# Engine orders set anew, filter iterations moved between stages, and a residual added by transposes

### What is the reference?

```python
# x (8,1,256,256) images, x_txt (8,128) tokens; D = 256
def tok(o):                       # the image filter, 10 iterations
    u, q = sigmoid(o / 0.5), 0
    for _ in range(10):
        g = conv(u, nabla_w)      # differences along rows and columns
        q = max(q - 0.5 * (g[0] * vf1 + g[1] * vf0), 0)
        Tq = conv(stack([vf1 * q, vf0 * q]), div_w)
        u = sigmoid((o - Tq) / 0.5)
    return (o - Tq) / 0.5
def txt(h):                       # 4 layers, 16 heads of 16, M = 1024
    for p in layers:
        h = layernorm(h + softmax(Q K^T / 4) V @ wc) * g1 + e1
        h = layernorm(h + relu(h @ w1 + b1) @ w2 + b2) * g2 + e2
    return h
h = concatenate([tok(x), txt(emb[x_txt] + positions)], axis=1)   # (8, 384, 256)
h = h + attn(layernorm(h))        # 8 heads, 2 kv heads, window 64, sink
h = h + spikes(relu(layernorm(h) @ W_fc.T)**2 @ W_proj.T)        # 5 steps
```

### Which lines change?

The parts themselves stay, but for one. The order in which TensorE, ScalarE and VectorE go through them is new in every stage. The first and the last text block hold one filter iteration instead of two; fusion steps 1 and 3 hold two instead of one. The last text block has a list of its own (`seam_step`). The carry of a residual into PSUM is issued as transposes (`is_transpose=True`) where it was a matmul with the identity. Below are the numbers of iterations, the loads, the carry, TensorE's text and seam blocks, VectorE's text, seam and first blocks and VectorE's fusion step; the lists of the other stages and of ScalarE are changed in the same way.

```diff
-BLOCK_ITERS = [2, 2, 2, 2, 2, 2, 2, 2, 2, 2, 2, 2, 2, 2, 2, 2]
+BLOCK_ITERS = [1, 2, 2, 2, 2, 2, 2, 2, 2, 2, 2, 2, 2, 2, 2, 1]
 TEXT_ITERS = sum(BLOCK_ITERS)
-FUSE_ITERS = [2, 1, 2, 1, 2, 0, 0, 0]
+FUSE_ITERS = [2, 2, 2, 2, 2, 0, 0, 0]
...
-                        (first_weights if i == 0 else first_ff_out)()
-                    if i == 1 and k < PAIRS - 1:
+                        first_weights()
+                        first_ff_out()
+                    if i == its - 1 and k < PAIRS - 1:
...
-                        mm(bank[:, at:at + P], src[:, c, P * t:P * t + P], ident[:], start=(t + c == 0), stop=False, skip_group_check=True)
+                        mm(bank[:, at:at + P], src[:, c, P * t:P * t + P], ident[:], start=(t + c == 0), stop=False, is_transpose=True, skip_group_check=True)
...
-            def block_step(a, f, it, its):
+            def block_step(a, f, it):
                 carry_attn(f)
                 project_out(f)
                 scores(a, 0)
@@ -686,53 +687,80 @@
                 hold_clock(a)
                 turn_probs(a, 0, 0)
                 ff1(f, 0)
+                ff1(f, 1)
                 turn_probs(a, 0, 1)
-                ff1(f, 1)
                 ff1(f, 2)
                 turn_probs(a, 1, 0)
                 attend(a, 0)
                 scores(a, 1)
-                turn_probs(a, 1, 1)
                 ff1(f, 3)
                 carry_ffn(f)
                 ff2(f, range(0, 1))
+                ff2(f, range(1, 2))
+                turn_probs(a, 1, 1)
+                ff2(f, range(2, 6))
                 attend(a, 1)
+                turn_probs(a, 2, 0)
+                ff2(f, range(6, 7))
+                turn_probs(a, 2, 1)
+                ff2(f, range(7, 8))
+                turn_attn(a + 1)
+                turn_rden(a, 0)
+                attend(a, 2)
+                turn_probs(a, 3, 0)
+                keys(a + 1, 1)
+                turn_probs(a, 3, 1)
+                keys(a + 1, 0)
+                attend(a, 3)
+                turn_rden(a, 1)
+                queries(a + 1)
+
+            def seam_step(a, f, it):
+                carry_attn(f)
+                project_out(f)
+                scores(a, 0)
+                hold_clock(a)
+                values(a)
+                turn_ffn(f)
+                hold_clock(a)
+                ff1(f, 0)
+                turn_probs(a, 0, 0)
+                turn_probs(a, 0, 1)
+                ff1(f, 1)
+                turn_probs(a, 1, 0)
+                attend(a, 0)
+                fuse_start()
+                scores(a, 1)
+                turn_probs(a, 1, 1)
+                ff1(f, 2)
+                ff1(f, 3)
+                attend(a, 1)
+                carry_ffn(f)
+                ff2(f, range(0, 1))
                 ff2(f, range(1, 2))
+                ff2(f, range(2, 6))
                 turn_probs(a, 2, 0)
-                ff2(f, range(2, 6))
+                ff2(f, range(6, 7))
                 turn_probs(a, 2, 1)
-                ff2(f, range(6, 7))
-                if a + 1 < BLOCKS:
-                    turn_attn(a + 1)
-                else:
-                    fuse_start()
-                    turn_x(0)
-                ff2(f, range(7, 8))
+                turn_x(0)
+                turn_rden(a, 0)
                 turn_probs(a, 3, 0)
                 attend(a, 2)
-                if a + 1 < BLOCKS:
-                    keys(a + 1, 1)
-                else:
-                    fuse_keys(0)
+                fuse_keys(0)
                 turn_probs(a, 3, 1)
-                if a + 1 < BLOCKS:
-                    keys(a + 1, 0)
-                turn_rden(a, 0)
+                ff2(f, range(7, 8))
                 attend(a, 3)
                 turn_rden(a, 1)
-                if a + 1 < BLOCKS:
-                    queries(a + 1)
-                else:
-                    for _ in range(4):
-                        hold_clock(BLOCKS)
-                    fuse_queries(0)
-                    fuse_values(0)
+                for _ in range(4):
+                    hold_clock(BLOCKS)
+                fuse_queries(0)
+                fuse_values(0)
 
...
-            def block_step(a, f, it, its):
+            def block_step(a, f, it):
                 columns_apart(it)
                 columns_weighed(it)
                 moments_attn(f)
+                rows_apart(it)
+                shift_attn(f)
                 head_max(a, 0)
-                shift_attn(f)
-                rows_apart(it)
                 advance_columns(it)
                 rows_weighed(it)
                 advance_rows(it)
                 flux_rows(it)
+                flux_cols(it)
                 head_max(a, 1)
+                divergence_columns(it)
+                divergence_rows(it)
+                divergence_both(it)
+                divergence_out(it)
+                head_max(a, 2)
+                head_max(a, 3)
+                columns_apart(it + 1)
+                reciprocals(a, 0)
+                columns_weighed(it + 1)
+                rows_apart(it + 1)
+                advance_columns(it + 1)
+                rows_weighed(it + 1)
+                advance_rows(it + 1)
+                flux_rows(it + 1)
+                flux_cols(it + 1)
+                moments_ffn(f)
+                divergence_columns(it + 1)
+                divergence_rows(it + 1)
+                reciprocals(a, 1)
+                divergence_both(it + 1)
+                divergence_out(it + 1)
+                normalise(a, 0)
+                normalise(a, 1)
+                if f < BLOCKS - PAIRS:
+                    shift_ffn(f)
+                if f >= BLOCKS - PAIRS:
+                    norm_ffn_last(f)
+                restart()
+
+            def seam_step(a, f, it):
+                columns_apart(it)
+                moments_attn(f)
+                rows_apart(it)
+                shift_attn(f)
+                columns_weighed(it)
+                head_max(a, 0)
+                advance_columns(it)
+                rows_weighed(it)
+                advance_rows(it)
+                head_max(a, 1)
+                flux_rows(it)
+                copy_text_first()
                 flux_cols(it)
                 divergence_columns(it)
                 divergence_rows(it)
                 divergence_both(it)
                 divergence_out(it)
                 head_max(a, 2)
-                if a == LAST:
-                    fuse_before()
-                if its > 1:
-                    columns_apart(it + 1)
                 head_max(a, 3)
-                if its > 1:
-                    columns_weighed(it + 1)
-                    rows_apart(it + 1)
-                if a == LAST:
-                    norm_x_first()
-                if its > 1:
-                    advance_columns(it + 1)
-                    rows_weighed(it + 1)
                 reciprocals(a, 0)
-                if its > 1:
-                    advance_rows(it + 1)
+                moments_x(0)
+                scale_biases()
                 reciprocals(a, 1)
-                if its > 1:
-                    flux_rows(it + 1)
-                    flux_cols(it + 1)
+                norm_x_first()
+                normalise(a, 0)
                 moments_ffn(f)
-                if its > 1:
-                    divergence_columns(it + 1)
-                    divergence_rows(it + 1)
-                    divergence_both(it + 1)
-                if a == LAST:
-                    normalise(a, 0)
-                    normalise(a, 1)
-                if its > 1:
-                    divergence_out(it + 1)
-                if a < LAST:
-                    normalise(a, 0)
-                    normalise(a, 1)
-                if f < BLOCKS - PAIRS:
-                    shift_ffn(f)
-                if f >= BLOCKS - PAIRS:
-                    norm_ffn_last(f)
+                normalise(a, 1)
+                norm_ffn_last(f)
                 restart()
 
             def first_step():
+                columns_apart(0)
+                positions_first()
+                columns_weighed(0)
                 head_pairs()
-                columns_apart(0)
-                columns_weighed(0)
+                advance_columns(0)
+                rows_apart(0)
+                rows_weighed(0)
                 row_pairs()
-                positions_first()
-                rows_apart(0)
-                advance_columns(0)
-                rows_weighed(0)
                 advance_rows(0)
+                head_max(0, 0)
                 flux_rows(0)
+                head_max(0, 1)
+                positions_rest()
                 flux_cols(0)
+                divergence_rows(0)
+                reciprocals(0, 0)
                 divergence_columns(0)
-                head_max(0, 0)
-                head_max(0, 1)
-                divergence_rows(0)
+                head_max(0, 2)
                 divergence_both(0)
+                head_max(0, 3)
                 divergence_out(0)
```

(261 more changed lines are left out.)

245 lines of the change are left out of this document (84 added, 161 removed).

### What does the profiler show before the change?

The page is one execution under the profiler, slowest core; times in us unless marked ns, Lnnn a source line. Parts: engine busy times, 40 slices in busy tenths (PEclk is TensorE's granted clock), DMA queues, the critical chain, the costliest instruction groups (busy, mean ns, idle before and its releaser), DMA issues.

```text
span 993.3 us, 18933 instructions
## 1 busy us (share of the span) xinstructions
PE 911.6 (92%) x6988; PEld 705.3 (71%) x6988; DVE 833.9 (84%) x1160; ACT 699.0 (70%) x2252; POOL 122.2 (12%) x147
## 2 busy tenths in 40 slices
PE   6599999999999999999999988989998999999997
PEld 5377777777777777777777776857675766767665
DVE  5889999999999999999999998986899599242542
ACT  2766877887877787787886775667767685776832
POOL 4301011101101101101101111101020111000000
PEclk8599999999999999999999999899999998999999
DMA  5312030121010211010220010000101000000000
GB/s 148 100 57 80 20 104 17 50 100 43 17 48 12 70 59 36 13 49 15 66 80 15 13 38 11 12 21 12 33 11 38 17 28 27 28 28 1 17 1 32
DMA packets 24924, 39.00 MB, mean 39 GB/s; under 512 B 4000, under 2 KB 20608, under 8 KB 23552
## 3 DMA queue, kind: packets, MB, share of 16 engines
q1 hardware_dynamic: 24448, 36.74, 11.8%
q0 software_dynamic: 384, 1.05, 0.4%
HBM read 22.21 MB, written 5.24 MB: 28 GB/s over the span
## 4 chain that ended last, share of the span: by engine, by line
DVE 46%; PE 25%; ACT 16%; issue 9%; DMA 2%; POOL 1%; SPq 0%; DVEq 0%; POOLq 0%; ACTq 0%
ACT prob L1104 8%; PE ps_t L865 6%; DVE f L1753 4%; DVE neg_max L1789 4%; PE ps_m L876 4%; DVE f L1780 4%; DVE f L1784 4%; DVE f L1775 4%; DVE p L1765 4%; ACT u L1091 3%; DVE f L1770 3%; DVE f L1748 2%; DVE f L1718 2%; DVE f L1737 2%; DVE f L1724 2%
## 5 line engine op out<-in xcount | busy, mean ns | idle before, releaser
L1104 ACT ACTIVATE prob<-ps_s,neg_max 128x128 f32<-128x128 f32 x512 | 181.3, 409 | 4.6 <-DVE neg_max L1789 4.6
L1104 ACT ACTIVATION_READ_ACCUMULATOR prob<-ps_s,neg_max 128x1 f32 x512 | 127.2, 250 | 0.0
L669 PE MATMUL ps_t<-w,hidT 128*128 128x256 f32 x512 | 125.7, 383 | 0.0
L1112 ACT ACTIVATE probT<-ps_t 128x512 f32<-128x512 f32 x128 | 81.1, 634 | 46.5 <-PE ps_t L615 31.9
L669 PEld LDWEIGHTS ps_t<-w,hidT 128*128 128x128 f32 x512 | 91.0, 190 | 12.1 <-ACT hidT L1188 3.0
L865 PE MATMUL ps_t<-km,w_fc 128*128 128x384 f32 x256 | 95.1, 508 | 1.0 <-ACT km L1302 1.0
L615 PE MATMUL ps_t<-ident,prob 128*128 128x128 f32 x512 | 82.0, 284 | 10.1 <-ACT probT L1112 5.1
L615 PEld LDWEIGHTS ps_t<-ident,prob 128*128 128x128 f32 x512 | 60.3, 144 | 34.0 <-issue 14.7
L1789 DVE TENSOR_REDUCE neg_max<-ps_s 128x8 f32<-128x1024 f32 x64 | 77.3, 1211 | 0.9 <-PE ps_s L605 0.8
L1361 ACT ACTIVATE prob<-ps_s,neg_max 128x128 f32<-128x128 f32 x192 | 53.9, 376 | 26.4 <-DVE neg_max L1970 26.0
L554 PE MATMUL ps_s<-hT_a,w_attn 128*128 128x256 f32 x256 | 67.5, 400 | 0.8 <-ACT hT_a L1131 0.8
(11 more groups left out here) (179 smaller groups left out, 2042.4 us busy)
## 6 DMA issues: line engine op xcount, KB each, us to landing
w<-in_w SPq DMA_DIRECT2D x8, 1024.0 KB, 5.0
u<-u SPq DMA_DIRECT2D x80, 63.0 KB
p<-p SPq DMA_DIRECT2D x80, 63.0 KB
w_attn<-in_w_attn SPq DMA_DIRECT2D x4, 768.0 KB, 4.7
out<-w SPq DMA_DIRECT2D x7, 384.0 KB, 2.6
o_all<-in_o SPq DMA_DIRECT2D x4, 512.0 KB, 4.5
filtered<-f_out SPq DMA_DIRECT2D x4, 512.0 KB, 3.2
x<-filtered SPq DMA_DIRECT2D x8, 256.0 KB, 2.7
```

What stands on the lines that cost most here:

```text
L669: last = mm(ps_t[:, 0, D * t:D * t + D], hidT[:, m, P * t:P * t + P], w2[:, m], start=False, stop=(m == MC - 1), skip_group_check=True)
L1104: last = A(prob[:, n % 2, hh], ps_s[n % 2][:, hh], ACT.Exp, scale=-1.0, bias=neg_max[:, n % 2, hh:hh + 1], accum_out=den)
L1112: A(probT[:, 4 * half:4 * half + 4].rearrange("p h k -> p (h k)"), ps_t[:, 1], ACT.Copy).then_inc(s["act_pT"], 1)
```

### How long did it take before?

| what | value |
|---|---|
| time, median of 3 (lowest to highest) | 993.16 us (992.34 to 994.73) |
| profiled execution, span | 993.3 us |
| TensorE matmul busy | 911.6 us (92%) |
| VectorE busy | 833.9 us (84%) |
| ScalarE busy | 699.0 us (70%) |
| GpSimd busy | 122.2 us (12%) |

### What was predicted before the run?

The prediction took VectorE to bound the text blocks and TensorE the fusion steps, of which 1 to 4 would pass to VectorE. Sum: 993.2 - 7 - 2 - 2 + 6 - 2 = 986 us, range 978 to 995.

### What happened to the run time?

Change in run time: +0.84%.

The changed kernel takes 1001.9 us (median of 4, 1000.16 to 1004.73) against 993.88 us for the kernel before (median of 4): a ratio of 1.0084 with a 95% interval of 1.0058 to 1.0111. It is slower by 8 us where 986 us was forecast, and lies outside the range of 978 to 995.

What follows compares the result with a forecast made beforehand.

Steps and rivals of the forecast that it cites:

- The new orders: Text blocks: can take at most the 0.8 us per block in which VectorE idles; counted as 2 us saved.
- the moved iterations: Block 0, last text block and first fusion step save 7, 2 and 2 us; fusion steps 1 to 4 lose 6.
- VectorE sets the text's pace, at 35.4 of 36.2 us: Steady text block of 36.2 us: VectorE has 35.4 us of work against TensorE's 34.2, so VectorE sets the pace.
- Fusion steps 1 to 4 pass from TensorE to VectorE and lose 6 us: All four become bound by VectorE at about 45.5 us each: 182 in place of 175.6 us, 6 us lost.
- Block 0 saves 7 us: Without its second iteration, the third and fourth head maxima come near 32.5 us instead of 39.3: about 7 us saved.
- The last text block saves 2 us, fusion step 0 2 more: Last block's VectorE work drops from 35.0 to 21 us, saving 2; less lag into the first fusion step saves 2.
- Carries as transposes give nothing: Carries of residuals into PSUM: as matmuls they take 275 ns each, 256 in all, close together; no gain from transposes.
- The slow case named in the prediction: Fusion steps stall at 48 us each (+16), block 0 saves only 4 us: about 1001 us; chance of slower 0.20.

### Why was the prediction wrong?

**The main cause.** The new order put VectorE's row difference, which reads two operands from SBUF, between the moments of the attention norm and the shift that needs GpSimd's result, where a head maximum that reads PSUM had been. GpSimd's small addition beside it took 1.08 us in place of 0.20, VectorE waited 0.93 us for it in each of 14 text blocks, and VectorE sets the pace there. With the head maximum alone put back between the two, the changed kernel took 988.0 us in place of 1001.9, and was faster than the one before (ratio 0.9947, interval 0.9927 to 0.9966). With the same order alone put into the kernel before, that went to 1007.7 us (ratio 1.0145).

**The new orders were counted as 2 us saved: this step failed.** The prediction said that orders could take at most the 0.8 us of VectorE idle time in a block, and gave them 2 us over the text. That bound is one-sided. An order can also add idle time, and this one did: 14 blocks went from 513.3 to 523.2 us. No term of the sum looked at GpSimd. With the head maximum put back, the same 14 blocks took 511.7 us, so the 2 us counted fit the new orders without this one exchange of places. The diff showed the shift directly behind the row difference, and the trace before had both durations: the GpSimd addition of the feed-forward norm at 1.08 us beside a divergence of the filter, which reads two operands from SBUF, and that of the attention norm at 0.20 us beside the maximum. Read together, they give 0.9 us a block. The feed-forward one, in the kernel before:

```profile
305.65 1.19 DVE L1770 TENSOR_TENSOR f<-p 128x1024 f32<-128x1024 f32 x1
...
305.81 1.08 POOL L470 TENSOR_TENSOR var_eps<-mv,eps_c 128x2 f32<-128x2 f32 x1 [11.50 <-DVE mv L1805]
```

**Moves and orders were added up as if independent: the split failed too.** The sum had the moved iterations gain 5 us (7, 2 and 2 saved, 6 lost) and the orders 2. With the iterations moved and all else as before, the kernel took 998.6 us against 992.2: the moves alone cost 5 to 6.4 us. The new orders (without the exchange) and the carries then earned 10.6 us, down to 988.0. That this comes near the forecast of 986 us is luck: both terms have another size, and the moves have the other sign.

**"VectorE sets the text's pace, at 35.4 of 36.2 us": right.** From projection to projection it is 35.6 of 36.6 us. 0.93 us of new waiting made most blocks about 0.8 to 0.9 us longer. With the carries as matmuls again TensorE had 9.8 us more to do over 14 blocks, and they took 2.3 us longer; the kernel's ratio to the one before (1.0102) stayed within the interval of the changed kernel's (1.0058 to 1.0111).

**"Fusion steps 1 to 4 pass from TensorE to VectorE and lose 6 us": close in size, with the start misread.** They took 184.5 us for 177.3, a loss of 7.2, with 44.7 us of VectorE work in steps of 46.3 us. The forecast took the stretch before as 175.6 us, by a window that ends 1.7 us early. And TensorE did not set the pace of all four before: the steps with one iteration took 44.2 and 46.0 us with 31.4 and 35.0 us of VectorE work, but the two with two iterations took 43.5 us each with VectorE at 41.0 and 41.5 us, as busy as TensorE at 41.1. All four together had 28.5 us in which VectorE idled. Two more iterations added 26.4 us of work; 19.2 of it went into that idle time and 7.2 lengthened the steps. The iterations moved alone, with the old orders, cost 9.5 us there. A wait like that of the text stands in these steps too, in both kernels: for the scale of the feed-forward norm VectorE waited 3.2 us in four waits (4.2 before), in the changed kernel each time behind a GpSimd addition of 1.08 us. No run takes it out.

**"Block 0 saves 7 us": the mechanism was right and the size was off.** It saved 4.0 us. The forecast had the third head maximum at 32.5 us, when the first half's exponentials end. They ended at 32.9 us, but the scores that the maximum reads ran on TensorE from 33.7 to 35.8 us, so it came at 35.9 us for 39.3; then VectorE waited 5.2 and 4.6 us for reciprocals spread by ScalarE. Freeing one engine exposed the next chain.

**"The last text block saves 2 us, fusion step 0 2 more": about right in sum.** Up to the fusion stage's first scores 2.1 us, in step 0 3.1 us. But with the iterations moved and the old orders kept, these were 0.2 and 1.2 us, and with the new lists and the head maximum put back 0.6 and 3.1 us. So the gain in step 0 is due to the new lists for the most part, and the 2 us of the last block were not robust.

**"Carries as transposes give nothing": right for the time as far as the runs resolve, with half of the reason missing.** The prediction named the length of a matmul record, 275 ns. A transpose's record takes 273 ns, but there are half as many, 64 for 128 on each of two tiles. That saves TensorE time where it has slack: 0.7 us a block, of which at most 0.2 us showed in the block's length.

**The slow case named in the prediction** (fusion steps stalling at 48 us each, block 0 saving only 4, 1001 us in all) had nearly the measured time. Its block 0 was right; the rest was luck, since the steps took 46.1 us on average and the time was lost in the text.

Left open: the late steps and the end took 2.8 us less than before in the profiled runs (151.5 for 154.3). No run isolates that.

### What carries over to other kernels?

Where an engine sets the pace, its list is a list of waits as well. Before an operation that needs another engine's result is given its place, look at what that other engine will run beside, and not only at how long its operation takes alone. A search over dependences with one fixed duration per operation would not see that a GpSimd operation takes 0.2 or 1.1 us by its neighbour. And when work is moved to a stage where another engine seems to be the bottleneck, add up both engines over that stage first: at 44.7 of 46.3 us the bottleneck had changed hands. Changes that are added up one by one can also be worth something else together, as the moves were here, which lost time with the old lists.

### What did the runs show of the hardware?

In the text's norms a GpSimd addition of 128x2 elements took 0.19 to 0.20 us beside a VectorE reduction from PSUM and 1.01 to 1.09 us when it met a VectorE operation of about 1.2 us with two SBUF operands, ending 0.05 to 0.06 us behind it. Beside VectorE's residual addition, whose two operands lie in PSUM and SBUF, such an addition took 0.19 us (kernel before, at 651.60 us). The order could be switched in either direction and the duration followed: 1.08 to 0.19 us with the maximum put back, 0.20 to 1.08 us with the same order set into the kernel before. VectorE's row difference did not get longer (1.19 to 1.23 us). By the Trainium skill, page "SBUF — State Buffer", section "SBUF: two separate sides", VectorE and GpSimd share one pair of SBUF ports as an exclusive lock, which a VectorE operation with two SBUF inputs holds against a GpSimd operation that reads SBUF; the other waits for the whole of it. The trace agrees: the addition starts 0.17 us behind the row difference, takes 1.08 us and ends with it, and takes 0.19 us beside the reduction.
